# A fused RWKV and mixture-of-experts kernel: WKV products on VectorE, a bias matmul over 128 rows, rounded squares from ScalarE, and new orders

**Trace summary.** One profiled execution on the slowest core, in us unless ns is written; L12 is line 12 of the kernel. 1 busy time (PEld: TensorE's weight loads), 2 busy tenths in 40 slices (PEclk: granted clock), 3 DMA queues, 4 the chain that ended last, 5 costly groups with the idle time before them and its releaser, 6 DMA issues.

```text
span 592.3 us, 9013 instructions
## 1 busy us (share of the span) xinstructions
PE 481.7 (81%) x2816; PEld 410.7 (69%) x2816; DVE 443.0 (75%) x950; ACT 324.8 (55%) x483; POOL 353.3 (60%) x284
## 2 busy tenths in 40 slices
PE   0764441687899989999799849997979999999794
PEld 0653331576778968887688738895868888888683
DVE  3669968597777597968999998878734767683635
ACT  2483265455557856777357536672558645543241
POOL 3484987966773298556777863778550481514351
PEclk9986765676799999999899969997989999999898
DMA  8940212223323223443233313241521244533232
GB/s 296 369 146 18 97 37 80 71 85 130 116 99 99 72 64 108 137 147 108 85 130 107 90 36 108 72 142 46 187 90 63 89 151 145 169 91 107 62 107 71
DMA packets 50908, 65.52 MB, mean 111 GB/s; under 512 B 4256, under 2 KB 46128, under 8 KB 50352
## 3 DMA queue, kind: packets, MB, share of 16 engines
q1 hardware_dynamic: 44720, 48.17, 25.1%
q0 software_dynamic: 6144, 16.79, 9.1%
HBM read 34.27 MB, written 30.67 MB: 110 GB/s over the span
## 4 chain that ended last, share of the span: by engine, by line
PE 70%; DVE 14%; issue 9%; ACT 3%; POOL 3%; DMA 1%; SPq 0%; POOLq 0%; ACTq 0%; DVEq 0%
PE bank L438 7%; PE bank L433 5%; PE bank L470 5%; PE bank L452 5%; PE bank L453 5%; PE bank L471 5%; PE bank L454 5%; PE bank L472 5%; PE bank L439 4%; PE bank L440 4%; PE bank L416 4%; PE bank L355 3%; PE bank L356 3%; PE bank L357 3%; PE bank L348 2%
## 5 line engine op out<-in xcount | busy, mean ns | idle before, releaser
L1175 POOL DMA_INDIRECT ye<-yg,slot x64 | 71.3, 1115 | 51.1 <-issue 33.2
L1160 POOL DMA_INDIRECT xg<-xnr,slot x64 | 74.0, 1156 | 40.4 <-issue 29.0
L470 PE MATMUL bank<-w_hi,sq_hi 128*128 128x256 f32 x256 | 74.5, 291 | 2.8 <-DVE sq_lo L1028 2.8
L647 ACT ACTIVATE sq<-bank 128x512 f32<-128x512 f32 x64 | 38.2, 597 | 64.3 <-PE bank L454 61.6
L471 PE MATMUL bank<-w_lo,sq_hi 128*128 128x256 f32 x256 | 72.5, 283 | 0.0
L472 PE MATMUL bank<-w_hi,sq_lo 128*128 128x256 f32 x256 | 72.3, 282 | 0.0
L1026 DVE CAST sq_hi<-sq 128x512 fp32r<-128x512 f32 x64 | 35.6, 556 | 43.2 <-ACT sq L649 38.5
L438 PE MATMUL bank<-w_hi,xgT_hi 128*128 x184 | 64.4, 350 | 0.0
L355 PE MATMUL bank<-xx_hi,w_hi 128*128 128x512 f32 x96 | 45.0, 469 | 21.2 <-issue 15.6
L452 PE MATMUL bank<-x_hi,w_hi 128*128 128x512 f32 x128 | 53.7, 419 | 8.4 <-issue 8.4
L440 PE MATMUL bank<-w_hi,xgT_lo 128*128 x184 | 54.6, 297 | 0.0
(11 more groups left out here) (159 smaller groups left out, 1407.8 us busy)
## 6 DMA issues: line engine op xcount, KB each, us to landing
xp<-xg SPq DMA_DIRECT2D x44, 256.0 KB, 2.9
yg<-yp SPq DMA_DIRECT2D x44, 256.0 KB
xg<-yp SPq DMA_DIRECT2D x2, 2944.0 KB, 14.6
xb<-x SPq DMA_DIRECT2D x8, 512.0 KB, 3.6
ye<-x SPq DMA_DIRECT2D x8, 512.0 KB, 3.6
out<-z SPq DMA_DIRECT2D x8, 512.0 KB, 3.0
ye<-weights SPq DMA_DIRECT2D x2, 1024.0 KB, 6.8
z<-weights SPq DMA_DIRECT2D x1, 1280.0 KB, 8.3
```

Of the source, the lines that this page charges most:

```text
L470: mul(ps, hi, w_hi[:, col], start=(j == 0 and t % 2 == 0), stop=False, skip_group_check=True)
L1160: nc.gpsimd.indirect_dma_start(xg[b % 2], bass.IndirectOffsetOnAxis(slot[:, b % 2, n, t:t + 1], 0), xnu(2 * b + t // TU)[:, t % TU * C:(t ...
L1175: nc.gpsimd.indirect_dma_start(ye[:, n, t, :], None, yg[b % 2], bass.IndirectOffsetOnAxis(slot[:, b % 2, n, row:row + 1], 0)).then_inc(ye_ ...
```

**Old kernel.**

| | before |
|---|---|
| median of three runs | 599.93 us |
| profiled execution | 594.21 us (span 592.3 us) |
| mean granted TensorE clock | 0.899 |
| TensorE (PE) busy | 481.7 us, 81% |
| VectorE (DVE) busy | 443.0 us, 75% |
| GpSimd (POOL) busy | 353.3 us, 60% |
| ScalarE (ACT) busy | 324.8 us, 55% |
| chain that ended last | PE 70%, DVE 14%, issue 9%, ACT 3%, POOL 3%, DMA 1% |

**Task.**

```python
xn = _layernorm(x)
# RWKV block on xn
h = _ln(xn, ln1_w, ln1_b)
xxx = h + (h - shifted(h)) * ts
k, v, r = xxx @ Wk.T, xxx @ Wv.T, sigmoid(xxx @ Wr.T)
x1 = xn + r * _wkv(time_first, k, v)     # a recurrence over the tokens
h2 = _ln(x1, ln2_w, ln2_b)
xxx2 = h2 + (shifted(h2) - h2) * ts
rc = sigmoid(xxx2 @ Wcr.T)
vv = relu(xxx2 @ Wck.T) ** 2 @ Wcv.T
attn = x1 + rc * vv
# experts on xn
gates = softmax(xn @ Wg + bg); top 2 of 8, renormalised
ffn = sum over the two of gate * (xn @ We[e] + be[e])
out = x + attn + ffn
```

**Modification.** Four things change together.

- The operand of the bias matmul (`be2`, `mask`) grows from 16 rows to 128; the rows above 16 of `be2` are set to zero.
- The rounded square `sq_hi` is written by ScalarE, behind relu and square; VectorE only subtracts.
- The WKV subtractions and products (`make_g`, `make_d`, `wkv_diff`, `wkv_gate`) go from GpSimd to VectorE (`wkv_gate(7)` stays on GpSimd). Some `xx_low` and `add_out` go to VectorE too, some `scale_h`, one `make_xn` and one `ln1_norm` to ScalarE.
- The lists of all engines, of the DMA queue and of `fills` are written anew.

```diff
-        be2 = sb("be2", [2 * E, C], f32r)
+        be2 = sb("be2", [P, C], f32r)
...
-        mask = sb("mask", [2 * E, 2, 2 * NPAIR], f32r)
+        mask = sb("mask", [P, 2, 2 * NPAIR], f32r)
...
-                    mul(ps, mask[:, b % 2, tile:tile + 1].to_broadcast([2 * E, P]), be2[:, :], start=True, stop=False)
+                    mul(ps, mask[:, b % 2, tile:tile + 1].to_broadcast([P, P]), be2[:, :], start=True, stop=False)
...
                 act_fn(sq[:, j % 2, :], sq[:, j % 2, :], ACT.Square).then_inc(sq_ready, 1)
+                act.wait_ge(sq_ready, n + 1)
+                from_zero(act, vv_done, n - 2)
+                act_fn(sq_hi[:, n % 3, :], sq[:, j % 2, :], ACT.Copy).then_inc(sq_hi_ready, 1)
...
             def split_squares(m, j):
                 n = HB * m + j
-                dve.wait_ge(sq_ready, n + 1)
-                from_zero(dve, vv_done, n - 2)
-                copy(sq_hi[:, n % 3, :], sq[:, j % 2, :]).then_inc(sq_hi_ready, 1)
                 dve.wait_ge(sq_hi_ready, n + 1)
                 tt(sq_lo[:, n % 3, :], sq[:, j % 2, :], sq_hi[:, n % 3, :], ALU.subtract).then_inc(sq_lo_ready, 1)
...
+            def make_g(u):
+                dve.wait_ge(m_ready, 4 * u + 2)
+                tt(kg[:, :, :], kg[:, :, :], mm[:, :, 0:U], ALU.subtract).then_inc(g_ready, 1)
...
+            def wkv_gate(u):
+                dve.wait_ge(v_used, u + 1)
+                dve.wait_ge(sg_ready, 2 * u + 2)
+                tt(ep[:, 0], ep[:, 0], ep[:, 1], ALU.mult).then_inc(y_own, 1)
...
-            ln1_rstd(0); ln1_norm(0); make_xn(0); scale_h(0); xx_low(0); make_g(0); ln1_rstd(1); ln1_norm(1)
-            make_xn(1); scale_h(1); make_d(0); xx_low(1); send_row(0, 0); send_row(0, 1); send_row(0, 2)
-            send_row(0, 3); send_row(0, 4); wkv_diff(0); ln1_rstd(2); wkv_gate(0); make_g(1); ln1_norm(2)
...
+            ln1_rstd(0); ln1_norm(0); make_xn(0); ln1_rstd(1); ln1_norm(1); make_xn(1); xx_low(1); send_row(0, 0)
+            send_row(0, 1); send_row(0, 2); send_row(0, 3); send_row(0, 4); send_row(0, 5); send_row(0, 6)
```

More of the change, by code:

```diff
@@ L153, in rwkv_moe @@
         stored = [sem(f"stored{i}") for i in range(NZ)]
-        consts_ready, hi_split, lo_split, be_hi_ready, be_ready = (sem(n) for n in (
-            "consts_ready", "hi_split", "lo_split", "be_hi_ready", "be_ready"))
+        consts_ready, hi_split, lo_split, be_zeroed, be_hi_ready, be_ready = (sem(n) for n in (
+            "consts_ready", "hi_split", "lo_split", "be_zeroed", "be_hi_ready", "be_ready"))
         ln1_own, ve1_ready, r1_ready, nb1_ready = (sem(n) for n in (
@@ new lines, in _ @@
+            load_pair(2); load_pair(3); store_pair(0); store_pair(1); load_pair(4); load_x(4); load_pair(5)
+            store_pair(2); load_pair(6); store_pair(3); store_pair(4); load_pair(7); load_x(5); store_pair(5)
+            load_pair(8); load_pair(9); store_pair(6); load_pair(10); store_pair(7); load_pair(11); store_pair(8)
+            load_pair(12); store_pair(9); store_pair(10); load_pair(13); load_pair(14); store_pair(11)
+            load_pair(15); store_pair(12); load_pair(16); store_pair(13); load_x(6); load_pair(17); store_pair(14)
@@ new lines, in _ @@
+            h_transposes(3, 1); pair_transposes(2); project_kv(2, 2); project_kv(2, 3); y_transposes(1, 0)
+            y_transposes(1, 1); project_r(2, 0); project_r(2, 1); pair_experts(2); pair_transposes(3); logits(3)
+            pair_experts(3); ranks(1); h2_transposes(1, 0); h2_transposes(1, 1); pair_transposes(4); pair_experts(4)
+            hidden(0, 0); pair_transposes(5); receptance(0, 0); receptance(0, 1); hidden(0, 1); values(0, 0)
+            project_kv(3, 0); hidden(0, 2); values(0, 1); y_transposes(2, 0); y_transposes(2, 1); hidden(0, 3)
@@ new lines, in _ @@
+            project_kv(3, 1); pair_experts(5); hidden(0, 4); values(0, 2); pair_transposes(6); project_kv(3, 2)
+            values(0, 3); values(0, 4); hidden(0, 5); pair_experts(6); pair_transposes(7); project_kv(3, 3)
+            h2_transposes(2, 0); h2_transposes(2, 1); hidden(0, 6); values(0, 5); hidden(0, 7); h_transposes(4, 0)
+            h_transposes(4, 1); values(0, 6); pair_experts(7); pair_transposes(8); hidden(1, 0); values(0, 7)
+            project_r(3, 0); pair_experts(8); pair_transposes(9); hidden(1, 1); project_r(3, 1); logits(4)
@@ new lines, in _ @@
+            pair_experts(9); pair_transposes(10); hidden(1, 2); values(1, 0); pair_experts(10); hidden(1, 3)
+            pair_transposes(11); values(1, 1); y_transposes(3, 0); y_transposes(3, 1); hidden(1, 4)
+            project_kv(4, 0); pair_experts(11); pair_transposes(12); project_kv(4, 1); hidden(1, 5)
+            pair_experts(12); pair_transposes(13); values(1, 2); h2_transposes(3, 0); h2_transposes(3, 1)
+            receptance(1, 0); pair_experts(13); pair_transposes(14); hidden(1, 6); values(1, 3); receptance(1, 1)
@@ new lines, in _ @@
+            pair_experts(14); pair_transposes(15); hidden(1, 7); values(1, 4); values(1, 5); project_kv(4, 2)
+            pair_experts(15); pair_transposes(16); hidden(2, 0); project_kv(4, 3); values(1, 6); pair_experts(16)
+            pair_transposes(17); hidden(2, 1); values(1, 7); h_transposes(5, 0); pair_experts(17)
+            pair_transposes(18); h_transposes(5, 1); hidden(2, 2); project_r(4, 0); pair_experts(18)
+            pair_transposes(19); project_r(4, 1); values(2, 0); hidden(2, 3); pair_experts(19); pair_transposes(20)
@@ new lines, in _ @@
+            y_transposes(4, 0); y_transposes(4, 1); values(2, 1); hidden(2, 4); project_kv(5, 0); pair_experts(20)
+            pair_transposes(21); project_kv(5, 1); values(2, 2); hidden(2, 5); pair_experts(21); logits(5)
+            pair_transposes(22); values(2, 3); hidden(2, 6); ranks(2); pair_experts(22); h2_transposes(4, 0)
+            h2_transposes(4, 1); pair_transposes(23); hidden(2, 7); values(2, 4); receptance(2, 0); receptance(2, 1)
+            pair_experts(23); values(2, 5); project_kv(5, 2); hidden(3, 0); values(2, 6); project_kv(5, 3)
@@ new lines, in _ @@
+            values(2, 7); hidden(3, 1); project_r(5, 0); project_r(5, 1); hidden(3, 2); values(3, 0); values(3, 1)
+            h_transposes(6, 0); h_transposes(6, 1); hidden(3, 3); values(3, 2); logits(6); y_transposes(5, 0)
+            y_transposes(5, 1); hidden(3, 4); values(3, 3); hidden(3, 5); receptance(3, 0); pair_transposes(24)
+            receptance(3, 1); hidden(3, 6); values(3, 4); pair_experts(24); pair_transposes(25); hidden(3, 7)
+            project_kv(6, 0); project_kv(6, 1); h2_transposes(5, 0); h2_transposes(5, 1); values(3, 5)
@@ new lines, in _ @@
+            pair_experts(25); project_kv(6, 2); pair_transposes(26); project_kv(6, 3); values(3, 6); values(3, 7)
+            project_r(6, 0); h_transposes(7, 0); h_transposes(7, 1); pair_experts(26); hidden(4, 0)
+            pair_transposes(27); hidden(4, 1); values(4, 0); logits(7); pair_experts(27); pair_transposes(28)
+            project_r(6, 1); hidden(4, 2); receptance(4, 0); ranks(3); pair_experts(28); pair_transposes(29)
+            hidden(4, 3); receptance(4, 1); project_kv(7, 0); project_kv(7, 1); values(4, 1); pair_experts(29)
@@ new lines, in _ @@
+            pair_transposes(30); hidden(4, 4); y_transposes(6, 0); y_transposes(6, 1); values(4, 2); hidden(4, 5)
+            pair_experts(30); pair_transposes(31); values(4, 3); values(4, 4); project_kv(7, 2); pair_experts(31)
+            pair_transposes(32); hidden(4, 6); values(4, 5); pair_experts(32); pair_transposes(33); hidden(4, 7)
+            h2_transposes(6, 0); h2_transposes(6, 1); values(4, 6); pair_experts(33); pair_transposes(34)
+            project_kv(7, 3); values(4, 7); hidden(5, 0); project_r(7, 0); pair_experts(34); hidden(5, 1)
@@ new lines, in _ @@
+            pair_transposes(35); project_r(7, 1); values(5, 0); pair_transposes(36); pair_experts(35); hidden(5, 2)
+            values(5, 1); pair_transposes(37); pair_experts(36); hidden(5, 3); y_transposes(7, 0)
+            pair_transposes(38); pair_experts(37); y_transposes(7, 1); hidden(5, 4); values(5, 2)
+            pair_transposes(39); pair_experts(38); hidden(5, 5); receptance(5, 0); pair_transposes(40)
+            pair_experts(39); hidden(5, 6); h2_transposes(7, 0); h2_transposes(7, 1); receptance(5, 1)
@@ new lines, in _ @@
+            pair_transposes(41); pair_experts(40); values(5, 3); values(5, 4); pair_transposes(42); pair_experts(41)
+            hidden(5, 7); values(5, 5); pair_transposes(43); pair_experts(42); hidden(6, 0); values(5, 6)
+            pair_transposes(44); pair_experts(43); hidden(6, 1); values(5, 7); pair_transposes(45); pair_experts(44)
+            hidden(6, 2); values(6, 0); pair_transposes(46); pair_experts(45); hidden(6, 3); values(6, 1)
+            pair_transposes(47); pair_experts(46); hidden(6, 4); pair_experts(47); values(6, 2); hidden(6, 5)
@@ L670, in pair_out, with ln1_norm, make_xn, scale_h @@
```

(165 more changed lines are left out.)

247 lines of the change are left out of this document (43 added, 204 removed), and 34 rows, old and new, of the table fills.

**Effect.** Change in run time: -5.0%.

The kernel takes 569.27 us after the change (median of four runs, 566.03 to 571.91) against 599.13 us before in the same comparison: a ratio of 0.950, with a 95% interval of 0.946 to 0.954. It is faster by 30 us.

What follows compares the result with a forecast made beforehand. TensorE was taken to bound most of the kernel, and the WKV chain through VectorE, ScalarE and GpSimd the stretch around 60 to 100 us. The sum was 600 - 15 - 12 = 573 us, range 550 to 597.

Steps and rivals of the forecast that it cites:

- The bias matmul, counted at 15 us: Where TensorE is full: 128 rows save 96 ns per bias matmul and 106 behind it, 92 times; 15 of 19 us counted.
- The shorter WKV chain at the start: At the start: four products per unit on VectorE shorten the chain by some 4 us a unit, 12 us in all.
- VectorE pays: On VectorE: moved products and low parts add about 50 us, less 35.6 us of rounding copies; below TensorE's load mid-kernel.
- The way to the other side: At the start: VectorE binds, 24 us over four units, ScalarE's waits hold expert pairs; about 615 us, slower chance 0.10.
- The squares on ScalarE: On ScalarE: it takes the rounding copies and gains about 38 us on a load of 55%, which should hide.
- the new orders: In the rewritten lists: counted as neutral, with no gain or loss in the sum.

**Why the prediction was right, and where it was not.**

The main cause of the 30 us is two parts of the change. The four WKV products taken off GpSimd are worth 20.5 us (579.1 us with them alone, against 599.6), and the bias matmul over 128 rows is worth 13.9 us (585.7 us alone); both together, with all engines' lists in their old orders, gave 564.5 us against 596.9 before (a ratio of 0.944), no slower than the whole change at 569.3 against 599.1 (0.950). The prediction of 573 us lay 4 us from the time. Its two gains were the right ones. That the sum came so near was in part luck: the larger gain was counted at 12 us and brought 20.5, while the rest of the change, counted as neutral, took some of it away. The reason given for the larger gain is not borne out.

**The bias matmul, counted at 15 us: right.** It measured 13.9 us put in alone, and some 17 us taken out of the finished kernel. The prediction summed an excess of 96 ns in the bias matmul and 106 ns in the product behind it. The second half was right: the product's mean fell from 350 to 298 ns over a line of which every second one follows a bias. The first half was too large: the bias matmul's own mean fell by 45 ns. The starts show it more plainly: from the bias to the second product behind it 0.54 us passed with 16 rows and 0.34 with 128, and a pair of tiles took 2.35 us and then 2.08. So the 16-row matmul costs more by what it holds up behind it. The page "TensorEngine Tiling (Array Packing)" of the Trainium skill, section "Tiling Modes", says that a change of the tiling mode drains TensorE. The two longer steps behind the 16-row matmul agree with that (0.31 and 0.23 us, against 0.22 and 0.12 behind the 128-row one), the step ahead of it does not (0.21 us against 0.33), and no run here reads the mode itself. Why the 16 rows cost more stays open.

**The shorter WKV chain at the start, counted at 12 us: the size was too small, and the mechanism is not borne out.** The step was: a product takes 2519 ns on GpSimd and 1479 on VectorE, so the chain gets shorter by some 4 us a unit, over the first three or four units, and no longer stands behind GpSimd's row sends. With the products alone the kernel gained 20.5 us, of which, in the profiled executions, 5.5 lay before the first expert tile and 11.7 between the first and the last. In the first unit, where the step has 4 us, the transposes of the WKV result came 0.9 us earlier. And with the products kept on VectorE, but work of the same size that nobody reads put on GpSimd in their old places, the kernel took 596.7 us against 596.9 before: nothing of the gain was left. Some 3 us of that loss may be the idle work's own, since the first expert tile came at 123.4 us with it and at 120.6 before the change; between the first and the last tile 3.8 of the 11.7 us stayed. So the products on VectorE are worth little while GpSimd is loaded as before: for the larger part at least, GpSimd's load is what costs.

It costs in two ways that the traces show. What stands behind it in GpSimd's queue starts later: the normalisation of the third unit began at 78.6 us with the idle work and at 71.3 without it. And VectorE's instructions stretch beside GpSimd's: with the products alone, VectorE's other work gave back 38 us of busy time. How the gain splits between the two stays open. With the idle work only 11.6 us came back on VectorE, while GpSimd's share of the chain that ended last rose from 3% to 11%; before the change it was 3% too, so the idle work need not cost in the same way as the products did.

**"VectorE pays", about 50 us for the moved work less 35.6 us for the rounding copies: wrong in sign.** VectorE's busy time fell by 36.9 us, from 443.0 to 406.1. With the rounding copies put back it was 437.3 us, still less than before. With the products alone it took on 41.6 us and rose by 3.6. The durations of before, from which the bill was made, already held waits for GpSimd: the 128x1024 low part of x2 averaged 1988 ns with a shortest of 1200, and 1230 ns after the change. That shortest time could be read before the change. The way to the other side that the prediction gave, VectorE binding the start and about 615 us, rested on the same bill and fell with it.

**The squares on ScalarE, counted as hidden, and the new orders, counted as neutral.** ScalarE gained 51.1 us (324.8 to 375.9), not 38; the rounding copies alone take it 40.5. With the rounding copies back on VectorE the finished kernel took 576.0 us instead of 569.3, so they are worth 6.7 us in the new orders. Yet the bias and the products alone, in the old orders, reached 564.5 us. So the new orders and the remaining moves together give back at least about what the squares bring; the intervals of the two ratios to before (0.941 to 0.948 for the two parts, 0.946 to 0.954 for the whole change) overlap a little. In the two traces (executions of 569.5 and 571.5 us), TensorE's idle time is 109.2 us with the two parts in the old orders and 117.9 us in the finished kernel, and GpSimd's share of the chain that ended last is 3% and then 23%. The waits that grew most are these, first with the two parts in the old orders and then in the finished kernel (engine and line, what ended the wait: us, times, longest):

```profile
PE bank L337 <- POOL nrm L1127: 22.6, 2, 15.3
...
PE bank L433 <- DVE xgT_lo L1053: 5.5, 2, 3.4
```

```profile
PE bank L337 <- POOL nrm L1173: 30.2, 4, 17.8
PE bank L433 <- DVE xgT_lo L1096: 22.7, 4, 8.1
```

The expert products wait 17 us longer for the low part of their rows, and the transposes 8 us longer for GpSimd's normalisation. That these two waits are the loss was not tried by itself; the new orders help elsewhere too ("issue" ahead of the bias matmul is 4.5 us with them, 18.4 with the old).

**What to carry to other kernels.**

Before VectorE's work is priced from a profile in which GpSimd is busy beside it, look at the shortest duration of each group next to its mean: where the mean is far above, waits for GpSimd may be in VectorE's rows, and moving GpSimd's work over can cost VectorE next to nothing (3.6 us for 32 products here). To tell a shorter chain from a lighter engine, put idle work of the same size back on the engine that was relieved, and check that it costs at the same places as the work did. A matmul with a short contraction between full ones is priced by the distance of the starts around it, not by its own duration.

**What the runs showed of the hardware that was not expected.**

Even a very small VectorE instruction can last until a GpSimd instruction beside it has ended. In the kernel before, a cast of 8 columns took 1.96 us, from 48.27 to 50.23 us, where the shortest of its line took 0.17; a GpSimd subtraction ran from 47.85 to 50.20:

```profile
48.27 1.96 DVE L824 CAST idxf<-idx 128x8 f32<-128x8 uint32 x1
```

```profile
47.85 2.35 POOL L1126 TENSOR_TENSOR xx_lo<-nrm,xx_hi 128x1024 fp32r<-128x1024 f32 x1 [1.87 <-ACT xx_hi L572]
```
